# Forty paced row scatters beside a matrix inverse instead of 64 unpaced ones

### What is the reference?

```python
def iterative_inv(mat, n_iter=6):
    K = mat
    V = swapaxes(K, -1, -2) / denom
    for _ in range(n_iter):
        KV = K @ V
        V = (0.25 * V) @ (13 * I - KV @ (15 * I - KV @ (7 * I - KV)))
    return V
...
kernel1 = softmax(einsum('bhnd,bhmd->bhnm', Q, K_l))
SV = (kernel1 @ iterative_inv(kernel2)) @ (kernel3 @ V)
out = SV @ w_proj
...
_, tidx = top_k(masked, 4)          # 4 experts of 16 for each of 4096 rows
combine = zeros((T, E)).at[arange(T)[:, None], tidx].add(tw)
```

### What does the change do?

Every scatter of the inverse's block waits for a count of TensorE's groups: number i of the 40 waits for i x 144 / 40 groups, rounded down. EARLY falls from 64 to 40, so that 88 remain for `kernel1`; its share per step, `per = -(-(TOPK * NR - early) // N)`, is then 3 instead of 2.

```diff
                 for t in range(min(NR, early - k * NR)):
                     if k == 0 and t in (0, NR // 4):
                         pool.wait_ge(rows_in[t // (NR // 4)], 16)
+                    wait(pool, mm_ok, (k * NR + t) * 6 * NG * ITERS // early)
                     scatter(nc, slots_dram, place[:, k, t:t + 1], xrows[:, t, :]).then_inc(sent, 16)
             pool.wait_ge(sent, 16 * early)
...
-                EARLY = 64
+                EARLY = 40
```

### What does the profiler show before the change?

The page is one execution under the profiler, slowest core; times in us unless marked ns, Lnnn a source line. Parts: engine busy times, 40 slices in busy tenths (PEclk is TensorE's granted clock), DMA queues, the critical chain, the costliest instruction groups (busy, mean ns, idle before and its releaser), DMA issues. The chain is left out here.

```text
span 2145.8 us, 36905 instructions
## 1 busy us (share of the span) xinstructions
PE 1865.2 (87%) x13022; PEld 1010.7 (47%) x13023; DVE 1530.8 (71%) x3868; ACT 1042.0 (49%) x1949; POOL 518.9 (24%) x580
## 2 busy tenths in 40 slices
PE   0998947899999999999989969979785888999998
PEld 0565612233333333333323325646585556888854
DVE  7997557888888888888888767258743895444456
ACT  3564404466666666666656654436432454222210
POOL 1342330000000000000150000010076885666610
PEclk9999958999999999999999988989997999999999
DMA  3466552003040404040440026200044523565565
GB/s 98 142 207 217 185 169 80 1 9 145 2 152 2 152 2 152 2 152 2 168 141 11 2 88 243 89 0 2 8 166 134 182 95 104 185 188 187 169 215 204
DMA packets 152934, 238.85 MB, mean 111 GB/s; under 512 B 18066, under 2 KB 121490, under 8 KB 151090
## 3 DMA queue, kind: packets, MB, share of 16 engines
q1 hardware_dynamic: 121170, 152.46, 22.2%
q0 software_dynamic: 23136, 75.65, 9.5%
q10 hardware_dynamic: 8448, 8.39, 1.1%
HBM read 116.23 MB, written 119.82 MB: 110 GB/s over the span
## 5 line engine op out<-in xcount | busy, mean ns | idle before, releaser
L1010 ACT ACTIVATE c_prob<-c_pst 128x512 f32<-128x512 f32 (+1 forms) x1152 | 599.4, 575 | 378.1 <-PE c_pst L968 239.8
L1114 DVE TENSOR_REDUCE c_mx<-c_pf 128x1 f32<-128x512 f32 x768 | 507.1, 684 | 90.5 <-PE c_pf L951 90.5
L951 PE MATMUL c_pf<-c_ka,c_qa 97*128 97x512 bf16 (+3 forms) x1280 | 437.5, 360 | 77.5 <-DVE c_mx L1114 37.5
L968 PE MATMUL c_pst<-c_qa,c_ka 100*128 100x512 bf16 (+3 forms) x1280 | 427.7, 352 | 17.5 <-DMA c_qa<-c_mT 13.9
L951 PEld LDWEIGHTS c_pf<-c_ka,c_qa 97*128 97x128 bf16 x1280 | 121.2, 98 | 402.3 <-DVE c_mx L1114 220.3
L984 PE MATMUL c_po<-c_prob,c_vh 128*32 128x512 f32 (+3 forms) x2560 | 297.4, 547 | 0.0
L1111 DVE CUSTOM_DVE_ANT_0 c_spare<-c_pf,c_cut 128x384 f32<-128x384 f32 (+3 forms) x512 | 242.8, 482 | 43.8 <-PE c_pf L951 42.9
L899 POOL IOTA c_zero<- 128x24 int32 x6 | 1.3, 214 | 724.2 <-PE c_po L984 724.2
L968 PEld LDWEIGHTS c_pst<-c_qa,c_ka 100*128 100x128 bf16 x1280 | 125.0, 98 | 107.7 <-ACT c_prob L1010 23.9
L1933 POOL DMA_INDIRECT s_parts<-x_yr,x_tags x144 | 140.5, 976 | 86.3 <-DVE x_yr L2544 63.4
L2431 PE MATMUL x_ps<-x_gu,x_xs 128*128 x576 | 136.9, 381 | 0.0
(11 more groups left out here) (371 smaller groups left out, 2945.6 us busy)
## 6 DMA issues: line engine op xcount, KB each, us to landing
s_slots<-c_zero POOLq DMA_DIRECT2D x6, 3264.0 KB, 22.6
x_xr<-s_slots SPq DMA_DIRECT2D x72, 272.0 KB, 2.8
x_rows<-s_parts SPq DMA_DIRECT2D x8, 2048.0 KB, 8.5
c_qa<-s_qs SPq DMA_DIRECT2D x32, 384.0 KB
c_ka<-s_ks SPq DMA_DIRECT2D x32, 384.0 KB
s_vs<-b_va SPq DMA_DIRECT2D x32, 256.0 KB, 3.7
c_vh<-s_vs SPq DMA_DIRECT2D x8, 1024.0 KB, 17.2
s_qs<-b_parts SPq DMA_DIRECT2D x16, 384.0 KB, 2.8
```

What stands on the lines that cost most here:

```text
L951: nc.tensor.matmul(pf[:, i % NF, 0:kn], qa[0:R0, s, fh, qt * P:(qt + 1) * P], ka[0:R0, s, fh, k0:k0 + kn], start=True, stop=True).then_inc ...
L968: mm = nc.tensor.matmul(pst[:, u % NS, at:at + qn], ka[0:R1, s, hh, kt * P:(kt + 1) * P], qa[0:R1, s, hh, qb * QB + q0:qb * QB + q0 + qn], ...
L1010: nc.scalar.activation(prob[:, g % NP, hh, 0:w], pst[:, u % NS, 0:w], ACT.Exp).then_inc(exp_ok, 1)
L1114: nc.vector.tensor_reduce(mx[:, fh, qt, part:part + 1], pf[:, i % NF, 0:kn], AX.X, ALU.max).then_inc(max_ok, 1)
```

### What were the times without the change?

| | before |
|---|---|
| median of 3 runs | 2151.11 us (2142.36 to 2151.91) |
| the profiled execution | 2147.48 us, span 2145.8 us |
| TensorE busy | 1865.2 us (87%) |
| VectorE busy | 1530.8 us (71%) |
| ScalarE busy | 1042.0 us (49%) |
| GpSimd busy | 518.9 us (24%) |
| scatters into the slots | 128, 127.8 us busy, started from 1559.0 to 1790.8, 2.5 us (median) from issue to landing |

### What did the forecast say?

GpSimd was taken to bound both touched stages, by its scatter tail in the inverse and its step in the first kernel. -11 us there and +31 here made +20 us, 2171 us, range 2160 to 2180.

### What happened to the run time?

Run time went up by 1.0%.

The changed kernel takes 2168.95 us (median of 10 runs, 2163.14 to 2171.76), the kernel before 2146.34 us (10 runs, 2140.12 to 2151.91) beside it. The ratio is 1.0101, with a 95% interval from 1.0087 to 1.0116: it is slower by 1.0%, some 22 us.

What follows compares the result with a forecast made beforehand.

Steps and rivals of the forecast that it cites:

- The limit in the first kernel: First kernel's loop: GpSimd sets the step, one normalisation and two scatters every 4.37 us, the reciprocal ready 3.7 us early.
- The rival: First kernel: third scatter fits into GpSimd's waiting, only the inverse's 11 us remain, 2140 us; faster by over 0.5% 0.06.
- The growth of the first kernel: First kernel's block, taking 88 scatters at 3 per step through step 29: grows by about 31 us.
- the last steps, free of scatters: End of the first kernel: without scatters, VectorE's pace of 4.3 us lets these steps win back some 3 us.
- about +5 up to the fifth normalisation: First kernel's start: 12 scatters instead of 8 before the first normalisation (+5.1); 4.1 us of GpSimd idling swallows further early growth.
- 22, 28 us: First kernel: about 22 periods grow by 1.27 to 5.64 us, +28 us together.
- This drain: First kernel: a reload of the tags in mid-step costs 1.5 us.
- The gain in the inverse: Inverse: with 40 spaced scatters the block closes about when the W copy does, 1636.3 instead of 1647.3, 11 us.
- the landing of the last scatter: End of the inverse: put 2.5 us behind the last issue at 1644.8, so at 1647.3.
- That spacing gives TensorE little: Inverse: TensorE is busy 19.2 of 20 us with scatters running beside it, so spacing them should give it little.

### Why the prediction came out right in its sum, and where two of its terms were off

The forecast was 2171 us, 20 us more than the 2151.11 known then. Measured were 2168.95 us, about 22 us more than the kernel before beside it (2146.34), and 20.4 us more by the two blocks that the change touches.

**The main cause.** 24 scatters went from a block in which only a tail of GpSimd's depended on them to one that GpSimd sets. A scatter occupies GpSimd for 1.27 us with its issue gap. In the first kernel the step grew from 4.37 to 5.64 us, just that, and the block from 155.6 to 190.9 us (+35.4). The inverse's block shrank only from 99.2 to 84.2 us (-14.9). The experiments bear this out from both sides, each time in the kernel before, with 64 scatters in either block: with no added scatter, but memsets that kept GpSimd busy for 1.0 us more in 24 steps, the block grew by 19.7 us; with 24 extra plain stores issued by SyncE instead, 94% of the bytes of 24 scatters, it grew by 1.2 us.

**The limit in the first kernel** was named as GpSimd, and that was read rightly from the step: in the kernel before, a normalisation (GpSimd's product of the exponentials and the reciprocals of their sums) starts as soon as the scatters ahead of it are issued, 3.7 us behind the end of the reciprocal it needs (1735.61 to 1739.28). In the changed kernel it is 6.7 us. The rival, that VectorE is as full (19.1 of 20 us) and the third scatter fits in beside it, falls: VectorE was full only because its 4.3 us of work per step were nearly the same length as GpSimd's 4.37, and at 5.64 it idles for 12.2 of 40 us.

**The growth of the first kernel** was put at 31 us and measured 35.4. The term that missed is the end: the last steps, free of scatters, were to win back some 3 us, and won back none. From the 26th normalisation to the next block it took 28.86 us before (1778.66 to 1807.52) and 28.95 after (1793.77 to 1822.72). With three scatters per step, 87 stand ahead of the 26th normalisation, where 58 did: 29 more, and not 24. The five that are spared behind it gain nothing, for VectorE holds the steps after the change:

```profile
1796.89 3.76 POOL L2192 TENSOR_TENSOR k_en<-k_e,k_rs 128x1024 f32<-128x1024 f32 x2
1803.29 1.90 POOL L2192 TENSOR_TENSOR k_en<-k_e,k_rs 128x1024 f32<-128x1024 f32 x1 [2.64 <-DVE k_rs L2287]
1807.37 1.90 POOL L2192 TENSOR_TENSOR k_en<-k_e,k_rs 128x1024 f32<-128x1024 f32 x1 [2.18 <-DVE k_rs L2287]
1811.45 3.76 POOL L2192 TENSOR_TENSOR k_en<-k_e,k_rs 128x1024 f32<-128x1024 f32 x2 [2.17 <-DVE k_rs L2287]
```

One step takes 4.08 us there, 0.3 less than before, but the kernel before was quick at its end too. Its last scatter starts at 1790.79, and its last four normalisations come in two close pairs:

```profile
1791.78 3.76 POOL L2191 TENSOR_TENSOR k_en<-k_e,k_rs 128x1024 f32<-128x1024 f32 x2
1796.92 3.76 POOL L2191 TENSOR_TENSOR k_en<-k_e,k_rs 128x1024 f32<-128x1024 f32 x2 [1.39 <-DVE k_rs L2286]
```

The other terms held within 1 to 2 us: about +5 up to the fifth normalisation, measured +5.7; from there to the 26th +29.6, of which 21 periods x 1.27 are 26.7 (the forecast had 22, 28 us), and the rest, 2.9, is a reload of the tags in the middle of a step: GpSimd writes new row tags into the tile that it scatters from, and has to wait until the scatters on their way have landed. This drain had been put at 1.5 us, and GpSimd idled 2.5 for it:

```profile
1732.11 0.96 POOL L1933 DMA_INDIRECT s_slots<-x_rows,place  x1 [0.31 <-issue]
1735.56 0.25 POOL L2182 IOTA x_rows<- 128x32 int32 x1 [2.50 <-DMA s_slots<-x_rows,place]
```

**The gain in the inverse** was put at 11 us and measured 14.9. The sum took the landing of the last scatter as what is removed, 1647.3 less 1636.3 (the end of ScalarE's copy into W), as if the 4.6 us from there to the next block stayed. Most of them went too. Where a scatter is the last work, the next block opens 7.2 to 7.5 us behind the end of its instruction (three kernels with 64 scatters and no other change there, and the one with 64 spaced). Where ScalarE's copy is last (40 scatters, not spaced), it opens 0.4 us behind the copy, and 1.4 in the changed kernel. So 14.2 us of the gain are the tail behind the copy, 15.65 less 1.43, and the other 0.7 is a copy that came earlier in its block. The Trainium skill, on its page Perfetto Trace Analysis, section DMA Instruction — SWDGE (GPSIMD), says that the end which the profiler reports for such an instruction is that of its descriptor generation and not of the data movement. The trace agrees: an instruction of 0.96 us, and 2.5 us from issue to landing.

**The two misses of 4 us cancel, and that is luck.** By the block boundaries the net is +20.4 for the +20 forecast. The sum was right; two of its terms were not.

**That spacing gives TensorE little** held. Without the waits that spread the scatters over TensorE's groups, 40 scatters left the kernel at ratio 1.0079 (1.0063 to 1.0096) with an inverse's block of 82.9 us; 64 with them at 0.9992 (0.9979 to 1.0004). The copy into W starts 81.9 to 82.9 us into the block in the kernel before, the changed one and those two.

The page Perfetto Trace Analysis of the Trainium skill, section DMA Optimizations, says that balancing DMAs over the engines that can issue them may help where the bottleneck is descriptor generation. In line with this, 24 extra plain stores on SyncE cost 1.2 us. No run here issued scatters with row indices from another engine.

### What carries over to other kernels?

Work moved off one block's tail is paid in the block that takes it: ask which engine sets that block's step, and multiply the work's time on that engine, issue gap included, by the number of steps. Steps at the end that are spared the work give it back only if no other engine is nearly as full: here VectorE was, and they gave nothing. Two engines that both look full can differ in this: the one whose next instruction starts the moment its own last one ends, while its operand has lain ready for 3.7 us, is the limit. A tail of indirect stores costs more than its issue time: here the block behind it opened 7.2 to 7.5 us after the last one's instruction. Count what is moved in whole scatters per step (88 over 32 steps are 3 per step, where 64 are 2); with this division anything over 64 makes the first steps 3. Whether moving only the few scatters behind the copy would pay was not tried.

### What was not expected of the hardware?

- The block opened 5.2 us behind the last scatter's issue in the changed kernel, and 7.2 to 7.5 where scatters had been issued back to back up to the end. What takes the 2 us isn't settled.
- The granted clock of TensorE from 1700 to 1740 was 0.88 in the changed kernel, a mean over stretches at its two levels (1.2 and 2.4 GHz). In the kernel with the memsets it was 1.00, with about the same work of TensorE in the same 40 us (26.9 us busy against 27.3):

```profile
1700.00:1740.00 40.00, 26.91 (x255) 18.55 (x256) 31.89 (x37) 15.94 (x22) 35.66 (x46) 1.00 0.23 76
```

  In the steps that GpSimd holds it cost nothing: apart from the two with a reload of the tags they took 5.63 to 5.68 us. At the end of the block it can. The kernel with 40 scatters not spaced has the same code in the first kernel's block, and the block took 192.6 us against 190.9. The stretch from the 26th to the 29th normalisation makes nearly all of it, 11.12 us at a granted clock of 0.85 against 9.52 at 1.00 (windows, the kernel without spacing first):

```profile
1796.89:1808.01 11.12, 9.27 (x79) 6.24 (x74) 8.07 (x11) 5.83 (x7) 6.70 (x4) 0.85 0.16 51
1793.77:1803.29 9.52, 7.67 (x79) 5.31 (x74) 8.09 (x11) 5.62 (x7) 6.68 (x4) 1.00 0.19 58
```

  At the lower clock VectorE waited 2.21 us there for TensorE's k_po, and 0.62 at the higher.
